# Four GNN layers on one core: layer 1's powers for two groups at a time, and a ring of its own for a difference

**Trace summary.** One profiled execution on the slowest core, in us unless ns is written; L12 is line 12 of the kernel. 1 busy time (PEld: TensorE's weight loads), 2 busy tenths in 40 slices (PEclk: granted clock), 3 DMA queues, 4 the chain that ended last, 5 costly groups with the idle time before them and its releaser, 6 DMA issues. The chain is left out here.

```text
span 6377.6 us, 142438 instructions
## 1 busy us (share of the span) xinstructions
PE 5354.6 (84%) x33332; PEld 3967.1 (62%) x33333; DVE 4979.6 (78%) x18648; ACT 3671.1 (58%) x10368; POOL 4299.5 (67%) x4060
## 2 busy tenths in 40 slices
PE   4888877289999588888888688869999899999995
PEld 1443333156666466666666588867778577777774
DVE  9998888389999488888887344457877698888895
ACT  4766666156666377777777233336666455555553
POOL 2777777578887578788886676757777455555552
PEclk9999999589999799999999899989999899999997
DMA  5400000079998699999997799989999565555662
GB/s 193 165 1 1 1 1 1 8 216 274 271 271 258 175 241 247 242 242 244 239 240 187 199 261 259 260 222 315 321 315 306 147 176 161 165 160 161 165 170 85
DMA packets 700236, 1206.22 MB, mean 189 GB/s; under 512 B 124791, under 2 KB 357591, under 8 KB 700017
## 3 DMA queue, kind: packets, MB, share of 16 engines
q1 hardware_dynamic: 563536, 934.56, 50.2%
q0 software_dynamic: 136480, 269.34, 16.9%
HBM read 784.62 MB, written 418.96 MB: 189 GB/s over the span
## 5 line engine op out<-in xcount | busy, mean ns | idle before, releaser
L983 POOL TENSOR_TENSOR l_rstd<-l_rstd,pow 112x4 f32<-112x4 f32 x336 | 413.0, 1229 | 572.4 <-DVE l_rstd L978 567.7
L994 ACT ACTIVATE l_new<-l_res,l_shift,l_rstd 112x128 f32<-112x128 f32 x1344 | 552.9, 487 | 250.3 <-DVE l_shift L988 246.3
L1017 POOL DMA_INDIRECT l_rows_in<-heads_rows,l_idx_in x448 | 547.1, 1221 | 130.8 <-issue 125.6
L616 POOL DMA_INDIRECT edges_dst<-carry_r,idx x432 | 424.8, 983 | 242.9 <-issue 242.0
L1017 POOL DMA_INDIRECT l_rows_in<-in_x,l_idx_in x448 | 494.5, 1104 | 130.4 <-issue 124.0
L1017 POOL DMA_INDIRECT l_rows_out<-other_rows,l_idx_out x448 | 484.1, 1081 | 136.5 <-issue 125.2
L1017 POOL DMA_INDIRECT l2a_rows_in<-x_rows,l2a_idx_in x448 | 434.5, 970 | 173.1 <-issue 161.6
L503 DVE CUSTOM_DVE_ANT_0 junk<-hotw,ps_rank 128x448 f32<-128x448 bf16 x864 | 501.5, 614 | 63.1 <-PE ps_rank L571 62.3
L1017 POOL DMA_INDIRECT l2b_rows_in<-h_rows,l2b_idx_in x448 | 455.7, 1017 | 132.2 <-issue 127.4
L1017 POOL DMA_INDIRECT l_rows_in<-own_rows,l_idx_in x448 | 455.6, 1017 | 129.7 <-issue 116.2
L457 ACT ACTIVATE to_win<-iota_win,past_win 128x448 bf16<-128x448 f16 x810 | 494.0, 654 | 71.7 <-PEq L171 64.9
(11 more groups left out here) (456 smaller groups left out, 17025.7 us busy)
## 6 DMA issues: line engine op xcount, KB each, us to landing
state_rows<-l_state SPq DMA_DIRECT2D x112, 469.0 KB, 4.4
heads_rows<-l2b_heads SPq DMA_DIRECT2D x112, 455.0 KB
l_late<-late_dst SPq DMA_DIRECT2D x224, 224.0 KB
x_rows<-l_new SPq DMA_DIRECT2D x224, 224.0 KB
own_rows<-l_tab SPq DMA_DIRECT2D x112, 448.0 KB
other_rows<-l_tab SPq DMA_DIRECT2D x112, 448.0 KB
l_other<-other_rows SPq DMA_DIRECT2D x112, 448.0 KB
l_own<-own_rows SPq DMA_DIRECT2D x112, 448.0 KB
```

Of the source, the lines that this page charges most:

```text
L616: pool.indirect_dma_start(dram["edges"][k], bass.IndirectOffsetOnAxis(ap=idx[:, r, k:k + 1], axis=0), carry[:, r, k, :], None, bounds_chec ...
L983: pool.tensor_tensor(self.rstd[:, b, :], self.rstd[:, b, :], self.t["pow"][0:W, 0:G], ALU.pow).then_inc(self.rstd_ready, 1)
L994: ins = act.activation(out[:, w, :], r[:, w, :], ACT.Identity, scale=self.rstd[:, b, w:w + 1], bias=self.shift[:, b, w:w + 1])
L1017: pool.indirect_dma_start(self.rows[:, r, w, :], None, self.table, bass.IndirectOffsetOnAxis(ap=self.idx[:, r, w:w + 1], axis=0)).then_inc ...
```

**Starting point.**

| what | us |
|---|---|
| median of three runs | 6354.36 |
| lowest, highest | 6346.65, 6370.91 |
| profiled execution, its own time | 6379.26 |
| span of its trace | 6377.6 |
| first and last gather of `l_rows_out` (layer 1) | 2145.7, 3467.0 |
| busy over the whole span: TensorE, VectorE, ScalarE, GpSimd | 5354.6, 4979.6, 3671.1, 4299.5 |

**Computes.**

```python
x_src, x_dst = x[src], x[dst]
h_e = relu(concat([x_src, x_dst]) @ w_e1 + b_e1)
edge_score = sigmoid((h_e @ w_e2 + b_e2)[:, 0])
h_in = segment_sum((x_src @ w_s2d + b_s2d) * edge_score[:, None], dst) / in_deg[:, None]
h_out = segment_sum((x_dst @ w_d2s + b_d2s) * edge_score[:, None], src) / out_deg[:, None]
h_g = relu(concat([h_in, h_out]) @ w_g1 + b_g1)
g = sigmoid(h_g @ w_g2 + b_g2)
fused = g * h_in + (1.0 - g) * h_out
x = layernorm(x + (fused + x))      # eps = 1e-5; (v + eps) ** -0.5 is the power
```

**Change tried.** In layer 1, GpSimd takes the power for two groups in one instruction, in the steps of odd groups, and does nothing of it in the steps of even ones; the exponent tile is 8 columns wide instead of 4. Shifts and normalization have lag 9 instead of 8, and the store has 10 instead of 9. The difference of the means goes to a new tile of four groups, `apart`. The wait for the normalized group four before moves from the difference to the mix. The other layers still use `power`.

```diff
+    def power_of_two_groups(self, pool, i, c):
+        if c % 2 == 0:
+            return
+        b = c % 4 - 1
+        wait_then_step(pool, self.var_ready, group(i, c) + 1, self.step)
+        pool.tensor_tensor(self.rstd[:, b:b + 2, :], self.rstd[:, b:b + 2, :], self.t["pow"][0:W, 0:2 * G].rearrange("p (b w) -> p b w", b=2),
+                           ALU.pow).then_inc(self.rstd_ready, 2)
...
+    apart = sb("apart", [W, 4, G, D])
...
-            steps(sp, [(9, store), (4, load_x), (2, load_late), (0, load)], 0, z.ng, NRING)
+            steps(sp, [(10, store), (4, load_x), (2, load_late), (0, load)], 0, z.ng, NRING)
...
-            steps(pool, [(8, lambda i, c: norm.power(pool, i, c)), (1, fetch)], 0, z.ng, NRING)
+            steps(pool, [(8, lambda i, c: norm.power_of_two_groups(pool, i, c)), (1, fetch)], 0, z.ng, NRING)
...
             def difference(i, c):
                 g, r = group(i, c), c % 2
                 dve.wait_ge(meaned, g * 2 + 2)
-                wait(dve, norm.normed, g - 4 + 1)
-                dve.tensor_tensor(res[:, c % 4, :, :], h[0][:, r, :, :], h[1][:, r, :, :], ALU.subtract)
+                wait(dve, resid, g - 4 + 1)
+                dve.tensor_tensor(apart[:, c % 4, :, :], h[0][:, r, :, :], h[1][:, r, :, :], ALU.subtract)
                 dve.wait_ge(x_in[r], loaded_count(z, i, c, 2))
-                wait(dve, resid, g - 4 + 1)
...
             def mix(i, c):
...
                 dve.wait_ge(rested, g + 1)
+                wait(dve, norm.normed, g - 4 + 1)
                 for w in range(G):
-                    ins = dve.scalar_tensor_tensor(res[:, c % 4, w, :], res[:, c % 4, w, :], gate[:, r, w:w + 1], rest[:, c % 4, w, :],
+                    ins = dve.scalar_tensor_tensor(res[:, c % 4, w, :], apart[:, c % 4, w, :], gate[:, r, w:w + 1], rest[:, c % 4, w, :],
...
-  (8, lambda i, c: norm.shifts(dve, i, c))
+  (9, lambda i, c: norm.shifts(dve, i, c))
...
-  (8, normalize)
+  (9, normalize)
...
-  "pow": sb("pow", [P, G])
+  "pow": sb("pow", [P, 2 * G])
```

More of the change, by code:

```diff
@@ L1312, in _ @@
                         (5, difference), (3, lambda i, c: edge_dots(i, c, 1)), (1, lambda i, c: place(i, c, 0)), (7, mix),
-                        (3, lambda i, c: own_part(i, c, 0)), (8, lambda i, c: norm.shifts(dve, i, c)), (1, lambda i, c: place(i, c, 1)),
+                        (3, lambda i, c: own_part(i, c, 0)), (9, lambda i, c: norm.shifts(dve, i, c)), (1, lambda i, c: place(i, c, 1)),
                         (3, lambda i, c: own_part(i, c, 1))], 0, z.ng, NRING)
@@ L1379, in _ @@
             steps(act, [(5, lambda i, c: copy_h(i, c, 0)), (7, sigmoid_gate), (3, own_scores), (5, lambda i, c: copy_h(i, c, 1)),
-                        (4, lambda i, c: means(i, c, 0)), (3, sigmoid), (4, lambda i, c: means(i, c, 1)), (2, copy_turned), (8, normalize),
+                        (4, lambda i, c: means(i, c, 0)), (3, sigmoid), (4, lambda i, c: means(i, c, 1)), (2, copy_turned), (9, normalize),
                         (6, relu_gate), (0, list_edges)], 0, z.ng, NRING)
@@ L2192, in gnn_kernel @@
         "ident": sb("ident", [P, P]), "iota_win": sb("iota_win", [P, z.nw], FP16), "iota_w": sb("iota_w", [P, W], FP16),
-        "ones": sb("ones", [P, P], BF16), "pow": sb("pow", [P, G]), "n_late": sb("n_late", [1, 3], I32),
+        "ones": sb("ones", [P, P], BF16), "pow": sb("pow", [P, 2 * G]), "n_late": sb("n_late", [1, 3], I32),
         "bias3": sb("bias3", [96, NB * D], BF16),
```

**After the run.**

| | before | after |
|---|---|---|
| median, us | 6361.54 of 6 runs | 6338.30 of 6 runs |
| lowest, highest | 6346.65, 6370.91 | 6331.72, 6342.96 |
| profiled execution, its span | 6379.26, 6377.6 | 6331.72, 6330.0 |

A forecast was written before the change was run, and what follows sets the result against it. GpSimd was taken to set layer 1's pace; 0.45 us saved a pair over 56 pairs gives about 25 us, against a drain longer by 1 to 3 us. Expected 6330 us, 8 times in 10 between 6303 and 6358.

The forecast's parts named there:

- The bound: Layer 1: GpSimd's instructions and gaps fill all 900 us, 11.9 us a group; savings come off until about 10.5 us.
- The price of eight columns: Layer 1's power on GpSimd: 1.59 us alone, 1.86 us beside other engines; a pair saves 0.50 us, 0.45 taken.
- Lags and drain: Layer 1: shifts, normalization and store come a step later; the drain grows by one nearly empty step, 1 to 3 us.
- The ring: Layer 1: the difference's separate ring adds no instruction; the wait moved to the mix covers the later normalization.
- The number: Whole kernel: 6330 us; chances faster by over 0.5% 0.32, within 0.5% 0.60, slower by over 0.5% 0.08.
- The slower rival: Layer 1: eight columns at 2.6 us (+14 us), GpSimd waiting for index lists: 6375 us; slower by over 0.5% 0.08.

**Why the time fell by 23 us, and where the prediction held.**

**The main cause.** GpSimd sets the pace of layer 1. It issues eight gathers a group, and each power cost it about 0.4 us just for being an instruction, beside 0.15 us a column. The change pays that once for two groups: 1.80 us for eight columns in place of 2 x 1.18, 0.56 us a pair. Layer 1's gathers then came every 11.64 us instead of 11.90 (1292.2 and 1321.3 us over 111 groups). In three more executions this stretch took 1296.0 us with the change, and 1318.2 and 1327.7 us in the two kernels named next, so its gain stands clear of the scatter. What shows it most closely is one experiment: with the eight columns taken as two instructions of four, and everything else of the change kept, the kernel took 6356.4 us, ratio 0.9999 to the kernel before (0.9990 to 1.0008). With the separate tile for the difference (the ring) and the later lags alone, and one power of four columns a group as before, it was 6357.7 us, also 0.9999.

**The bound.** The prediction took GpSimd as the limit of layer 1 because its instructions and their issue gaps fill the 900 us looked at, though the page of the profile has it busy for 67% of the span, below TensorE and VectorE. That held, before and after. It also said that savings there come off the end down to about 10.5 us a group, from TensorE's busy time of 10.3. This step was too generous: with only two columns in the power, at 11.33 us a group, GpSimd already waited 15.0 us in 1260 for variances from VectorE, and 34 to 36 us came off the changed kernel (compared by the ratios to the kernel before) where 53 were expected. The wait is about 16 us of the layer; the two columns, at 0.92 us where 0.85 were expected, are another 4. The limit of an engine's busy time is not the limit of the chain that runs through it. It didn't matter at 11.64 us.

**The price of eight columns.** The prediction extrapolated it from one row for four columns and one for two: 1.59 us alone and 1.86 us beside the other engines. Measured: 1.64 and 1.80 (1.83 in another execution). The two errors are small and of opposite sense. Saved a pair: 0.50 us by the sum, 0.45 taken, 0.56 measured in the power and 0.52 in the gathers' pace (2 x 0.262). That 56 pairs of it came out at 23 us and not at 29 is the longer drain and the scatter between executions.

**Lags and drain.** A drain longer by 1 to 3 us was forecast. From the last gather to the next stage it took 62.0 us before, 65.1 and 63.3 us in two executions after, so 1.3 to 3.0 us more.

**The ring.** The prediction only said that it adds no instruction and that the moved wait covers the later normalization. That held: together with the later lags, and without the wide power, it changed nothing. But the changed kernel without it, the difference put behind the shift so that it can run at all, took 6348.8 us against 6336.8 on the same chip. So the ring is a precondition in the old place of the difference, and without it, with the difference moved, 12 us of a gain of 21 were lost. Gathers 6 ns longer on average would explain about 6 us of it, but two traces of each kernel are only 2 us apart in layer 1 and its drain and 6 in layer 3, where no line differs. The cause of this part stays open.

**The number.** Forecast 6330 us, 24 below the 6354 then known, the likeliest case being within 0.5%. Measured 6338.3 us, 23 below a median of before that three more runs had moved to 6361.5. The 8 us between forecast and time come almost all from that median. The slower rival, eight columns at 2.6 us and GpSimd waiting for index lists, 6375 us, didn't happen: eight columns took 1.80 us, and GpSimd had no waits. Of its 21 us the columns are 13 to 14; the rest, for the waits, was worked out from no row.

**What to carry to other kernels.**

Find the engine that is never idle in the stage, counting its issue gaps with its busy time, and price each of its small instructions as a fixed part and a part by size; merging two of them is worth the fixed part once, and nothing if it is split again. Before counting on more, look at what that engine would wait for next: the chain through the other engines answers before their busy time is full. When a stage is made later, look for the buffer whose reader has moved. Here a tile of its own kept the whole gain, and the kernel with the writer moved instead lost about half of it, while the wait itself seemed to hold nobody up. And where two kernels differ by a third of a per cent, take more than one trace of each before a stretch is made the cause.

**What the runs showed of the hardware that was not expected.**

GpSimd's instructions get longer beside some of VectorE's. In the kernel after, VectorE and GpSimd from 2813.27 us:

```profile
2813.27 0.69 DVE L1277 TENSOR_TENSOR l_full<-l_full,l_late 112x512 f32<-112x512 f32 x1
2813.87 1.44 POOL L1025 DMA_INDIRECT l_rows_out<-other_rows,l_idx_out  x1 [0.30 <-issue]
2813.87 0.62 DVE L1298 TENSOR_TENSOR l_hot_w<-l_hot,l_score 128x448 f32<-128x448 f32 x1
2814.41 0.69 DVE L1284 TENSOR_TENSOR l_pre<-l_ps_z,l_rows_in 128x512 f32<-128x512 f32 x1
```

The gather that began under the first two of these took 1.44 us, others in the same pipeline 0.95. The power behaves alike: the one at 3453.38 us, begun under `l_full<-l_full,l_late` of VectorE, took 1.92 us, the ones at 3472.07 and 3486.38 us, with VectorE idle, 1.64. On average it was 1.76 to 1.86 us in four executions.

It is not VectorE's being busy that counts. Of 619 gathers between 2400 and 3300 us of the kernel after, 386 began while VectorE was in an operation with both inputs in SBUF (the on-chip memory): they took 1.09 us on average, 224 of them over 1.0 us. The other 233 took 0.95 us on average, six of them over 1.0, though 183 of them began beside a VectorE operation with one input or with one of two in PSUM (where TensorE's sums land), as `l_pre<-l_ps_z,l_rows_in`. In another execution the figures are 380 gathers at 1.105 us and 234 at 0.95. Against 0.95 us the mean gather (1.04 us) loses 0.09 us and a power 0.16 us, so an estimated 0.8 us of the 11.6 us of a group is lost in this way.

The Trainium skill, page "SBUF — State Buffer", section "SBUF: two separate sides", says that VectorE and GpSimd share a pair of SBUF ports, held for a whole instruction by whichever starts first, also when VectorE's operation has two SBUF inputs and GpSimd's reads SBUF. The counts agree with it. So does a gather at 2818.52 us: it began beside `l_pre`, whose other input is in PSUM, and took 0.95 us, though an operation with two SBUF inputs began 0.21 us later. They show it in one direction only: the 154 operations `l_hot_w<-l_hot,l_score`, with two SBUF inputs, took 0.610 to 0.647 us each, though GpSimd was busy for nearly 80% of the time (237.8 of 300 us).
